# A graph network on one core: two norms handed to ScalarE, rows for the scatter summed by TensorE, a capture ring of 14 units

## The chip, the cores and the metric

One core of one Trainium2 chip runs the whole program. Its engines are named as in the profile: PE (TensorE), DVE (VectorE), ACT (ScalarE), POOL (GpSimd) and SP (SyncE, which here only issues DMAs). The metric is the device time of one execution in microseconds (us). The kernel before was timed three times.

## The reference, cut to what matters

There are 50000 nodes with 128 features, and 50000 edges sorted by their target node `dst`. A first network (three mean-aggregating layers) and a second one (two attention layers over the edges) are each added to their input:

```python
h = maximum(layernorm(x), 0)
x = x + L0(h, src, dst, ...)
h = maximum(layernorm(x), 0)
x = x + L1(h, node_vec, edge_weight, edge_attr_64, (src, dst), ...)

# L0, three times (the first two times followed by relu(layernorm(h, g, b))):
agg = segment_sum(h[edge_src], edge_dst);  h = ((agg + h) / (deg + 1)) @ W + b

# L1, twice:
k_j = k[src] + e;  v_j = v[src] + e         # e = concat(cos(rel_t * Wt + bt), msg) @ We
attn = segment_softmax(einsum(q[dst], k_j) / sqrt(C), dst)
out = segment_sum(attn * v_j, dst) + x @ Wskip + bskip
```

## The kernel before

The edges lie on the 128 partitions in order of `dst`, 392 to a partition, and are worked on in 56 *units* of J = 7 edges per partition, so that a unit is a tile of 128 x 896 float32 (448 KB). A segment sum is a scan along the partition: for each of the seven columns of 128 features, `row = before * cont + row` (one DVE `scalar_tensor_tensor` each); `lastf` then keeps the last edge of each node, and nodes without edges fill the slots that are left. All tables between stages are in DRAM in this edge order, and rows of source nodes are fetched by POOL's indirect DMAs, seven of 128 rows each per unit.

`build` runs seventeen phases, each a block in which every engine has its own instruction stream, ordered by semaphores, with a barrier behind each: setup, indices, `first_phase` (norm and first weights), `sage_phase(1)` (layer 1, which also computes the edge embeddings), `sage_phase(2)` (layer 2), `resid_phase` (residual and second norm), and for each attention layer `score_phase`, `softmax_phase`, `weighted_phase`. Short fix phases stand between them: they mend the segments that run over a partition's end. For this the scan's rows must be read where a partition's first segment ends, so POOL saves each finished half of the ring R by an indirect DMA that drops all rows but those wanted. This is the *capture*. With RING = 8 the ring has 8 units, a capture takes CHUNK = 4 of them, and a stage has 14 captures.

What sets the order of work in the stages that the change touches:

- POOL issues the gathers of unit u into R[u % RING] once DVE has finished unit u - RING + 1 (semaphore `xe`), and at every CHUNK-th unit first a capture, and waits for its landing before the next unit. This is the loop from L821 in `sage_phase` and from L1258 in `resid_phase`.
- DVE works in iterations k: scan, selection of last rows (L917, L1333) and addition (L919, L1335) of unit k, statistics of units k or k-1, and the multiplication by the inverse deviation of unit k-2 (L951, L1346).
- ACT takes the squares, the square root (L987, L1377), the copies out of PSUM (L994, L1003, L1012, L1385, L1393), and in layer 1 the sine (L1021) and the edge embeddings (L1038). Sine and root are in different tables: ahead of L987 and of L1021 the profile has an ACT_TABLE_LOAD.
- SP issues loads three units ahead and the stores, in one fixed order per iteration; a wait in it holds all that follows. In layer 1 the embeddings go from tile E, a ring of EB = 4 units, to DRAM (L868).
- In the last stage, `weighted_phase(1, out)`, DVE weighs the values (L1805), adds the skip product out of PSUM to x1 (L1815), scans (L1824), selects (L1834), adds (L1836), and POOL scatters the unit's rows to the output (L1745), seven DMAs of 128 rows. A unit's tile C is one of four.

The waits in question, in the root's and the normalisation's place in layer 2:

```python
            def deviation(u):
                act.wait_ge(s["ve"], u + 1)
                if u >= 2:
                    act.wait_ge(s["nm"], u - 1)
                act.activation(sd[:, u % 2, :], ve[:, u % 2, :], ACT.Sqrt).then_inc(s["sd"], 1)
```

## Time and profile before

| | us |
|---|---|
| median of 3 runs (lowest, highest) | 4859.37 (4853.61, 4865.46) |
| the profiled execution | 4870.35 |
| its span in the profile | 4868.6 |

The stages in the span, read from the first and last instructions of each: setup and indices 0 to 350, first 350 to 889, layer 1 889 to 1516, layer 2 1531 to 2113, residual 2129 to 2756, scores 2771 to 3304, softmax to 3364, weighted 3364 to 3655, scores 3667 to 4201, softmax to 4261, weighted with scatter 4261 to 4857; the gaps are fix phases.

How to read it: each instruction has a line of the kernel, an engine and the tiles it writes and reads (out<-in). Busy time is the union of an engine's instructions; idle time is put down to what ended it. "issue" is idle time in which the engine waited for nothing that the profile shows. For POOL an indirect DMA's busy time is the making of its descriptors, not the transfer.

### The profile page before, as it was taken

The page shows a single profiled execution, that of the slowest core. Times are in us where ns is not written, and L with a number is a line of the kernel's source. Part 1 is how long each engine was busy: PE and PEld are TensorE (multiplying, and loading weights), DVE is VectorE, ACT ScalarE, POOL GpSimd, SP SyncE. Part 2 cuts the span into 40 slices and gives each one's busy share as a digit, 9 for nine tenths or more (in the row PEclk, how much of TensorE's full clock was granted, in tenths as well). Part 3 has the DMA queues.
Part 4 walks back from the last instruction along what each step waited for, and adds up shares of the span by engine and source line. Part 5 has one row for each costly group of instructions (what it writes and reads, how often), then busy time and mean ns, then how long its engine had stood idle before and what let it go on. Part 6 is the DMA issues. An engine that isn't in the chain of part 4 may idle for free. (4 is left out here: it accounts for less than half of the span.)

```text
span 4868.6 us, 50687 instructions
## 1 busy us (share of the span) xinstructions
PE 3188.5 (65%) x13590; PEld 2125.1 (44%) x13590; DVE 3641.1 (75%) x7455; ACT 1760.9 (36%) x4721; POOL 2935.4 (60%) x2865
## 2 busy tenths in 40 slices
PE   1817778488883666637778688882886888365552
PEld 0205556366663444424444344442663444254441
DVE  5968889699993888857777366668994676777773
ACT  0006777588883555534444311111440111011110
POOL 0017777576663777757777477770006777267776
PEclk9958999799997555557777677786886787665555
DMA  3117787577774777757777466663995766265552
GB/s 119 39 47 225 254 259 256 171 251 247 249 238 136 229 234 234 227 169 270 260 270 268 169 201 201 204 192 140 378 339 171 210 202 196 75 232 182 182 183 76
DMA packets 542130, 995.91 MB, mean 205 GB/s; under 512 B 148367, under 2 KB 302807, under 8 KB 540782
## 3 DMA queue, kind: packets, MB, share of 16 engines
q1 hardware_dynamic: 442870, 805.40, 49.9%
q0 software_dynamic: 98976, 187.28, 13.4%
q8 instruction: 110, 1.80, 0.2%
q14 instruction: 174, 1.43, 0.1%
HBM read 544.99 MB, written 585.83 MB: 232 GB/s over the span
## 5 line engine op out<-in xcount | busy, mean ns | idle before, releaser
L1685 PE MATMUL psB<-w,hsT 128*128 128x256 f32 x1568 | 566.8, 488 | 0.0
L1745 POOL DMA_INDIRECT out<-C,node_i x392 | 424.9, 1084 | 228.4 <-issue 117.0
L1620 DVE TENSOR_TENSOR KV<-psB,E 128x512 f32<-128x512 f32 x448 | 277.1, 620 | 326.4 <-PE psB L1685 326.2
L1267 POOL DMA_INDIRECT R<-t,gl_i x392 | 437.6, 1116 | 122.9 <-issue 117.0
L830 POOL DMA_INDIRECT R<-t,gl_i x392 | 409.9, 1046 | 122.8 <-issue 116.8
L582 POOL DMA_INDIRECT R<-in_x,xidx_i x392 | 390.1, 995 | 147.9 <-issue 119.3
L830 POOL DMA_INDIRECT R<-t,src_i x392 | 387.0, 987 | 149.1 <-issue 114.9
L1554 POOL DMA_INDIRECT H<-hx,gl_i x392 | 387.0, 987 | 119.6 <-issue 119.3
L1554 POOL DMA_INDIRECT H<-c,gl_i x392 | 385.1, 982 | 119.5 <-issue 119.2
L1660 ACT ACTIVATE hsT<-psA 128x512 f32<-128x512 f32 x224 | 115.0, 543 | 920.3 <-PE psA L1671 918.3
L1070 PE MATMUL psA<-ident,X 128*128 128x128 f32 x784 | 164.9, 373 | 399.9 <-DVE X L951 287.3
L1685 PEld LDWEIGHTS psB<-w,hsT 128*128 128x128 f32 x1568 | 321.0, 230 | 147.9 <-issue 81.8
L913 DVE SCALAR_TENSOR_TENSOR R<-R,cont 128x128 f32<-128x128 f32 x782 | 276.1, 353 | 130.1 <-DMA R<-t,gl_i 95.2
L1878 ACT ACTIVATE hT<-psA 128x512 f32<-128x512 f32 x224 | 115.1, 543 | 596.5 <-PE psA L1907 594.3
L1920 PE MATMUL psB<-w,hT 128*128 128x128 f32 x1568 | 326.6, 368 | 0.0
L1083 PE MATMUL psB<-w,hT 128*128 128x128 f32 x1568 | 314.4, 357 | 0.0
L1429 PE MATMUL psB<-w,hT 128*128 128x256 f32 x784 | 313.6, 531 | 0.0
L1070 PEld LDWEIGHTS psA<-ident,X 128*128 128x128 f32 x784 | 123.5, 189 | 429.8 <-DVE X L951 302.2
L1920 PEld LDWEIGHTS psB<-w,hT 128*128 128x128 f32 x1568 | 272.7, 260 | 63.9 <-issue 53.0
L1671 PE MATMUL psA<-ident,H 128*128 128x128 f32 x784 | 147.0, 345 | 224.3 <-DMA H<-c,gl_i 113.4
L1083 PEld LDWEIGHTS psB<-w,hT 128*128 128x128 f32 x1568 | 262.4, 251 | 63.3 <-issue 63.0
L1824 DVE SCALAR_TENSOR_TENSOR R<-R,cont 128x128 f32<-128x128 f32 x782 | 275.0, 352 | 17.9
(392 smaller groups left out, 7661.2 us busy)
## 6 DMA issues: line engine op xcount, KB each, us to landing
t<-O SPq DMA_DIRECT2D x112, 448.0 KB
edge_emb<-E SPq DMA_DIRECT2D x112, 448.0 KB
E<-edge_emb SPq DMA_DIRECT2D x112, 448.0 KB, 5.1
vj<-KV SPq DMA_DIRECT2D x112, 448.0 KB
V<-vj SPq DMA_DIRECT2D x112, 448.0 KB, 6.3
t<-O SPq DMA_DIRECT2D x56, 462.0 KB, 2.8
xe<-R SPq DMA_DIRECT2D x56, 448.0 KB
t0e<-O SPq DMA_DIRECT2D x56, 448.0 KB, 3.5
```

Of the source, the lines that this page charges most:

```text
L582: nc.gpsimd.indirect_dma_start(R[:, u % ring, j, :], None, x[:, :], bass.IndirectOffsetOnAxis(st.xidx_i[:, t:t + 1], 0)).then_inc(rows_in[ ...
L830: nc.gpsimd.indirect_dma_start(R[:, u % RING, j, :], None, table[:, :], bass.IndirectOffsetOnAxis(index[:, t:t + 1], 0)).then_inc(rows_in[ ...
L913: own.mark(nc.vector.scalar_tensor_tensor(row, before, st.cont[:, t:t + 1], row, ALU.mult, ALU.add))
L1070: ins = nc.tensor.transpose(psA[:, 2 * (u % slots) + h, j * P:(j + 1) * P], X[:, u % NB, (lo + j) * P:(lo + j + 1) * P], st.ident[:, :])
L1083: ins = nc.tensor.matmul(bank[:, j * P:(j + 1) * P], hT[:, u % 2, (lo + j) * P:(lo + j + 1) * P], st.w[layer][:, :], start=False, stop=(j ...
L1267: nc.gpsimd.indirect_dma_start(R[:, u % RING, j, :], None, st.t2[:, :], bass.IndirectOffsetOnAxis(st.gl_i[:, t:t + 1], 0)).then_inc(rows_i ...
L1429: ins = nc.tensor.matmul(bank[:, j * 2 * P:(j + 1) * 2 * P], hT[:, u % 2, (lo + j) * P:(lo + j + 1) * P], st.w4[:, 0, 2 * P:4 * P], start= ...
L1554: nc.gpsimd.indirect_dma_start(H[:, v % KB, j, :], None, table[:, :], bass.IndirectOffsetOnAxis(st.gl_i[:, t:t + 1], 0)).then_inc(rows_in[ ...
L1620: nc.vector.tensor_tensor(KV[:, v % VB, lo:lo + n, :, :], psB[:, b, 0:n * 2 * P].rearrange("p (j c d) -> p j c d", c=2, d=P), E[:, v % QB, ...
L1685: ins = nc.tensor.matmul(bank[:, j * 2 * P:(j + 1) * 2 * P], hsT[:, v % 2, (lo + j) * P:(lo + j + 1) * P], st.w4[:, conv, 0:2 * P], start= ...
L1745: nc.gpsimd.indirect_dma_start(out[:, :], bass.IndirectOffsetOnAxis(st.node_i[:, t:t + 1], 0), C[:, u % OB, j * P:(j + 1) * P], None, boun ...
L1920: ins = nc.tensor.matmul(bank[:, j * P:(j + 1) * P], hT[:, u % 2, (lo + j) * P:(lo + j + 1) * P], weights, start=False, stop=(j == n - 1))
```

## The change

- RING becomes 14, so CHUNK is 7: eight captures a stage instead of fourteen, of 49 edges a partition instead of 28. POOL may run up to 13 units ahead of the scan, and a capture needs the scan of five units before the one gathered next, where it needed two.
- Layer 1: EA has 3 buffers, E 2 (XB), where both had 4. Every second unit ACT takes the sine ahead of the root.
- Layer 2: the multiplication by the inverse deviation goes from DVE (one operation of 896 columns) to ACT (seven Copy activations with a scale, in place). DVE's reciprocal moves ahead of the next unit's sums and waits for the root and, from unit 2 on, for ACT's normalisation of two units before.
- Residual: DVE takes the statistics by `bn_stats` (seven of 128 columns) and puts mean and variance together from them; ACT computes relu(x * rs + shift) in seven activations from A into C. The reduce, the subtraction of the mean and the multiplication leave DVE, the seven Squares leave ACT. ACT's and SP's loops get one iteration longer.
- The last stage is a phase of its own, `scatter_phase`. DVE scans; ACT selects the last rows (seven Copy activations with `lastf` as scale, into RL); PE adds them in PSUM to the skip product by a matmul with the identity; DVE adds x1 out of PSUM into C, two units behind the scan. POOL scatters as before.
- `weighted_phase` keeps only the first attention layer's part.

```diff
-RING = 8
+RING = 14
...
-    LB, OB, NB, AHEAD, EB, VB = 4, 4, 4, 3, 4, 4
+    LB, OB, NB, AHEAD, EB, XB, VB = 4, 4, 4, 3, 3, 2, 4
...
-            E = sb("E", [P, EB, 2, J, P])
+            E = sb("E", [P, XB, 2, J, P])
...
@@ sage_phase, DVE @@
+            def inverse(u):
+                dve.wait_ge(s["sd"], u + 1)
+                if not embed and u >= 2:
+                    dve.wait_ge(s["nm"], u - 1)
+                nc.vector.reciprocal(rs[:, u % 2, :], sd[:, u % 2, :]).then_inc(s["rs"], 1)
+                dve.wait_ge(s["rs"], u + 1)
...
             for k in range(NU + 6):
+                if not embed and 2 <= k < NU + 2:
+                    inverse(k - 2)
                 if k < NU:
                     sums(k)
                 if 1 <= k <= NU:
                     variance(k - 1)
                     own.wait()
-                if 2 <= k < NU + 2:
-                    dve.wait_ge(s["sd"], k - 1)
-                    own.link(nc.vector.reciprocal(rs[:, k % 2, :], sd[:, k % 2, :]))
+                if embed and 2 <= k < NU + 2:
+                    inverse(k - 2)
                 if 1 <= k <= NU:
                     variance_of_mean(k - 1)
-                if 2 <= k < NU + 2:
+                if embed and 2 <= k < NU + 2:
                     normalise(k - 2)
                     dve.wait_ge(s["nm"], k - 1)
...
@@ sage_phase, ACT @@
                 if u >= 2:
-                    act.wait_ge(s["nm"], u - 1)
+                    act.wait_ge(s["rs"], u - 1)
                 act.activation(sd[:, u % 2, :], ve[:, u % 2, :], ACT.Sqrt).then_inc(s["sd"], 1)
+
+            def normalise(u):
+                act.wait_ge(s["rs"], u + 1)
+                act.wait_ge(s["sq"], u + 1)
+                for j in range(J):
+                    x = X[:, u % NB, j * P:(j + 1) * P]
+                    ins = act.activation(x, x, ACT.Copy, scale=rs[:, u % 2, j:j + 1])
+                ins.then_inc(s["nm"], 1)
...
+                if not embed and 2 <= k < NU + 2:
+                    normalise(k - 2)
                 if k < NU:
                     squares(k)
                 if 1 <= k <= NU:
-                    deviation(k - 1)
-                    if embed:
+                    if not embed:
+                        deviation(k - 1)
+                    elif k % 2:
+                        deviation(k - 1)
                         encode(k - 1)
+                    else:
+                        encode(k - 1)
+                        deviation(k - 1)
...
@@ resid_phase, DVE @@
-                own.link(nc.vector.tensor_reduce(total[:, u % 2, :], a, AX.X, ALU.add))
...
-                nc.vector.scalar_tensor_tensor(wide(C[:, u % CB, :]), per_row(total[:, u % 2, :]), -1.0 / P, a,
-                                               ALU.mult, ALU.add).then_inc(s["mean"], 1)
-
-            def normalise(u):
-                c = wide(C[:, u % CB, :])
-                nc.vector.scalar_tensor_tensor(c, c, 0.0, per_row(rs[:, u % 2, :]), ALU.max, ALU.mult
-                                               ).then_inc(s["nm"], 1)
+                for j in range(J):
+                    own.mark(nc.vector.bn_stats(stats[:, j, :], a[:, j, :]))
+
+            def variance(u):
+
+                me, qe, mo, qo = (stats[:, :, k] for k in (1, 2, 4, 5))
+                own.wait()
+                own.mark(nc.vector.tensor_tensor(apart[:, :], me, mo, ALU.subtract))
+                own.mark(nc.vector.tensor_tensor(total[:, u % 4, :], me, mo, ALU.add))
+                own.link(nc.vector.tensor_tensor(both[:, :], qe, qo, ALU.add))
+                own.link(nc.vector.scalar_tensor_tensor(apart[:, :], apart[:, :], P / 4.0, apart[:, :],
+                                                        ALU.mult, ALU.mult))
+                if u >= 2:
+                    dve.wait_ge(s["sd"], u - 1)
+                nc.vector.tensor_tensor(ve[:, u % 2, :], both[:, :], apart[:, :], ALU.add).then_inc(s["ve"], 1)
+
+            def inverse(u):
+                dve.wait_ge(s["sd"], u + 1)
+                if u >= 2:
+                    dve.wait_ge(s["nm"], u - 1)
+                own.link(nc.vector.reciprocal(rs[:, u % 2, :], sd[:, u % 2, :]))
+                nc.vector.scalar_tensor_tensor(shift[:, u % 2, :], total[:, u % 4, :], -0.5, rs[:, u % 2, :],
+                                               ALU.mult, ALU.mult).then_inc(s["rs"], 1)
+                dve.wait_ge(s["rs"], u + 1)
 
             for k in range(NU + 2):
+                if k >= 2:
+                    inverse(k - 2)
                 if k < NU:
                     sums(k)
...
+                    variance(k)
...
@@ resid_phase, ACT @@
+            def normalise(u):
+                act.wait_ge(s["rs"], u + 1)
+                if u >= CB:
+                    act.wait_ge(sc[u % CB], 16 * (u // CB))
+                    act.wait_ge(s["tp"], 2 * (u - CB) + 2)
+                for j in range(J):
+                    ins = act.activation(C[:, u % CB, j * P:(j + 1) * P], A[:, u % AB, j * P:(j + 1) * P], ACT.Relu,
+                                         scale=rs[:, u % 2, j:j + 1], bias=shift[:, u % 2, j:j + 1])
+                ins.then_inc(s["nm"], 1)
...
-            for k in range(NU + 4):
+            for k in range(NU + 5):
+                if 4 <= k < NU + 4:
+                    features(k - 4)
+                if k >= 5:
+                    products_out(k - 5)
+                if 2 <= k < NU + 2:
+                    normalise(k - 2)
                 if k < NU:
-                    squares(k)
...
+                    deviation(k)
```

The new `scatter_phase`, cut to what DVE, ACT and PE do for a unit (its `transposes`, `features` and POOL's scatter are those of before; the loads go in the order V, H, X1 of each unit). DVE runs `sums(k)` and `rows(k - 2)` in iteration k, ACT `features(k)` and `last_sums(k - 1)`; `sums` begins with the weighing and the seven scan steps follow; the last four lines are PE's, for each half of a unit behind its skip product:

```python
            def sums(u):
                dve.wait_ge(v_in[u % LB], 16 * (u // LB + 1))
                if u >= RING:
                    dve.wait_ge(s["rl"], u - RING + 1)
                    if u % CHUNK == 0:
                        dve.wait_ge(*captured(u // CHUNK - 2))
...
                ins.then_inc(s["scan"], 1)
                dve.wait_ge(s["scan"], u + 1)

            def rows(u):
                dve.wait_ge(x_in[u % XB], 16 * (u // XB + 1))
                if u >= OB:
                    dve.wait_ge(scat[u % OB].sem, gone[u % OB] + 16 * J * (u // OB))
                for h, (lo, n) in enumerate(HALVES):
                    dve.wait_ge(s["y"], 2 * u + h + 1)
                    part = slice(lo * P, (lo + n) * P)
                    ins = nc.vector.tensor_tensor(C[:, u % OB, part], psB[:, 2 * (u % 2) + h, 0:n * P],
                                                  X1[:, u % XB, part], ALU.add)
...
            def last_sums(u):
                act.wait_ge(s["scan"], u + 1)
                if u >= 2:
                    act.wait_ge(s["y"], 2 * (u - 2) + 2)
                for j in range(J):
                    t = u * J + j
                    ins = act.activation(RL[:, u % 2, j * P:(j + 1) * P], R[:, u % RING, j, :], ACT.Copy,
                                         scale=st.lastf[:, t:t + 1])
                ins.then_inc(s["rl"], 1)
...
                    pe.wait_ge(s["rl"], u + 1)
                    nc.tensor.matmul(bank[:, 0:n * P], st.ident[:, :], RL[:, u % 2, lo * P:(lo + n) * P],
                                     start=False, stop=True).then_inc(s["y"], 1)
```

## Rows read from the trace of the kernel before

**Rows 1.** the page, part 1: busy us (share of the span) and instructions, by engine

```profile
PE 3188.5 (65%) x13590; PEld 2125.1 (44%) x13590; DVE 3641.1 (75%) x7455; ACT 1760.9 (36%) x4721; POOL 2935.4 (60%) x2865
```

**Rows 2.** busy time by stage: us, five engines, PE clock, DMA share, GB/s

```profile
889.00:1516.00 627.00, 465.05 (x2464) 364.97 (x2464) 536.94 (x1064) 512.62 (x839) 401.15 (x406) 0.88 0.72 229
1531.00:2113.00 582.00, 335.48 (x1289) 250.36 (x1290) 455.59 (x784) 283.87 (x728) 424.90 (x406) 0.56 0.71 223
2129.00:2756.00 627.00, 455.49 (x1402) 257.33 (x1402) 455.28 (x728) 277.82 (x1176) 458.30 (x408) 0.72 0.73 248
3364.00:3655.00 291.00, 223.05 (x1289) 169.30 (x1289) 271.74 (x840) 116.36 (x224) 13.91 (x14) 0.87 0.95 357
4261.00:4857.00 596.00, 319.94 (x1290) 240.50 (x1290) 393.88 (x672) 59.46 (x112) 439.45 (x406) 0.57 0.53 174
```

**Rows 3.** residual stage, groups: busy us, mean ns, idle before and releaser

```profile
L1267 POOL DMA_INDIRECT R<-t,gl_i x392 | 437.6, 1116 | 122.9 <-issue 117.0 <-POOLq L67 3.7 <-DVE A L1335 1.8
...
L1330 DVE SCALAR_TENSOR_TENSOR R<-R,cont 128x128 f32<-128x128 f32 x391 | 138.3, 354 | 132.4 <-DMA R<-t,gl_i 120.2
L1369 ACT ACTIVATE SQ<-C 128x128 f32<-128x128 f32 x392 | 115.6, 296 | 334.2 <-DVE C L1341 334.2
...
L1341 DVE SCALAR_TENSOR_TENSOR C<-total,A 128x896 f32<-128x896 f32 x56 | 61.1, 1092 | 2.0
L1337 DVE TENSOR_REDUCE total<-A 128x7 f32<-128x896 f32 x56 | 60.8, 1086 | 1.9
...
L1252 POOL DMA_INDIRECT cap<-R,cap_i x14 | 19.1, 1366 | 12.2 <-DVE A L1335 8.3 <-issue 4.0
```

**Rows 4.** lines L1267 and L1745: ns min/median/max, first and last start

```profile
L1267 POOL DMA_INDIRECT R<-t,gl_i x392: 940/945/1862, 2129.8 to 2707.6; - x196
...
L1745 POOL DMA_INDIRECT out<-C,node_i x392: 982/982/1893, 4282.3 to 4842.9; - x196
```

**Rows 5.** timeline of the residual stage: start us, us, what

```profile
2413.78 0.94 POOL L1267 DMA_INDIRECT R<-t,gl_i  x1 [0.31 <-DVE A L1335]
...
2413.82 1.09 DVE L1337 TENSOR_REDUCE total<-A 128x7 f32<-128x896 f32 x1
2414.94 1.09 DVE L1341 SCALAR_TENSOR_TENSOR C<-total,A 128x896 f32<-128x896 f32 x1
2415.03 1.81 POOL L1267 DMA_INDIRECT R<-t,gl_i  x1 [0.30 <-issue]
```

**Rows 6.** groups of gathers in the score, layer-1 and layer-2 stages

```profile
L1554 POOL DMA_INDIRECT H<-hx,gl_i x392 | 387.0, 987 | 119.6 <-issue 119.3 <-PE psA L1671 0.3
...
L830 POOL DMA_INDIRECT R<-t,src_i x392 | 387.0, 987 | 149.1 <-issue 114.9 <-POOLq L67 30.0 <-DVE X L919 3.1
...
L830 POOL DMA_INDIRECT R<-t,gl_i x392 | 409.9, 1046 | 122.8 <-issue 116.8 <-POOLq L67 3.6 <-DVE X L919 1.8
```

**Rows 7.** last weighted stage, groups

```profile
L1745 POOL DMA_INDIRECT out<-C,node_i x392 | 424.9, 1084 | 228.4 <-issue 117.0 <-DVE C L1836 111.1 <-DMA out<-C,node_i 0.3
L1920 PE MATMUL psB<-w,hT 128*128 128x128 f32 x784 | 190.9, 414 | 0.0
...
L1734 POOL DMA_INDIRECT cap<-R,cap_i x14 | 14.6, 1041 | 4.3 <-issue 4.3
```

**Rows 8.** layer-1 stage, groups

```profile
L1021 ACT ACT_TABLE_LOAD x56 | 71.8, 1283 | 1.0
...
L962 DVE RECIPROCAL rs<-sd 128x7 f32<-128x7 f32 x56 | 11.3, 201 | 7.1 <-ACT sd L987 5.2
```

**Rows 9.** timeline of the layer-1 stage, SyncE's queue and ACT

```profile
1201.93 1.13 SPq L868 DMA_DIRECT2D edge_emb<-E  x2
...
1212.34 0.60 ACT L1038 ACTIVATE E<-psB 128x512 f32<-128x512 f32 x1 [1.09 <-PE psB L1107]
```

**Rows 10.** DMA issues: KB each, median us to landing

```profile
L<-t0e SPq DMA_DIRECT2D x56, 448.0 KB, 5.4
```

**Rows 11.** groups of the residual fix stage

```profile
L1490 DVE TENSOR_REDUCE ve<-SQ 128x1 f32<-128x128 f32 x1 | 0.3, 286 | 0.0
```

302 lines of the change are left out of this document (183 added, 119 removed).

## The prediction

> **What bounds the kernel now.** The page's first part says DVE 75%, PE 65%, POOL 60% busy [rows 1]: a mean over seventeen stages that barriers separate, each with a limit of its own. So the second view is busy time by stage [rows 2]. In the layer-1 stage DVE is busy 536.9 of 627 us and ACT 512.6; in the first weighted stage DVE has 271.7 of 291 us. In layer 2, the residual stage and the last weighted stage no engine is above 79% busy, and there the third view, groups by line, decides. In the residual stage POOL issues 392 row gathers of mean 1.116 us, and before 384 of them it idles 0.3 us with "issue" as the cause, 117.0 us in all [rows 3]: POOL never waits for anyone, while DVE waits 120.2 us for the gathered rows. 392 x 1.116 + 117 + 13 captures x (1.366 + 0.30) = 576 us, and the gathers run from 2129.8 to 2707.6 [rows 4]: this stage is as long as POOL's instruction stream. The last weighted stage gives the same account: 392 x 1.084 + 117 + 13 x (1.041 + 0.30) = 559 us [rows 7] against 4282.3 to 4842.9 [rows 4].
>
> What makes a gather 1.116 us when the median is 0.945 [rows 4]? The timeline: DVE's L1341, which reads two SBUF operands of 896 columns, starts at 2414.94; the gather that starts at 2415.03 takes 1.81 us. Beside TENSOR_REDUCE (L1337, 2413.82), one operand, the gather at 2413.78 takes 0.94 [rows 5]. The excess over 0.945 is 392 x 0.171 = 67 us here, with four such DVE operations of 896 columns a unit (L1333, L1335, L1341, L1346): 0.30 us each. By the same division: score stage, one a unit, mean 0.987, 0.29 us each; layer 1, three, 0.987, 0.10; layer 2, four, 1.046, 0.18 [rows 6]; last weighted stage, three, 392 x (1.084 - 0.982) = 40 us, 0.24 [rows 4, 7]. So 0.10 to 0.30 us per operation is the band.
>
> **The change, part by part.** Times are against the profiled execution, 4870.35 us (span 4868.6); the median of the timed runs, 4859.37, lies 11 us lower, and I carry the differences over to it.
>
> *Residual stage.* Off DVE go the reduce (L1337) and the two 896-column operations L1341 and L1346 (1.09 us each, by the first's row [rows 3]); on come seven bn_stats of 128 columns, five tiny operations and one more at the inverse; ACT loses seven Squares with their accumulator reads and gets seven scaled Relus. Since POOL is the stage, DVE's own time does not count; two of four blocking operations going does. New stream: 392 x 0.945 = 370, plus issue 117, plus 7 captures (instead of 13 ahead of the last gather) x 1.34 = 9, plus the excess of the 112 operations left: 11 us at 0.10, 34 at 0.30. I take 26, nearer to this stage's own 0.30. That is 523 us, a gain of **54** (46 to 69; if the excess stays 67 whatever DVE does, 13).
> Is something else late then? The pace becomes 9.3 us a unit. DVE: seven scan steps 7 x 0.38 = 2.7, two operations 2.2, seven small ones at 0.2, as the reciprocal has [rows 8], 1.4, together 6.3, and bn_stats. No row shows that one. Nearest is TENSOR_REDUCE over 128 columns, 0.286 us [rows 11]; pipelined it could be 0.2, a two-pass form twice 0.286 = 0.57. I take 0.286: DVE needs 8.3 of 9.3 us. ACT: 278 us busy, and 392 Squares of 0.296 us with their accumulator reads give way to 392 Relus of about the same [rows 2, 3], so lower still. PE is unchanged at 455 us. DMA: 0.73 of 627 us is 458 us; in 570 us a share of 0.80, and the first weighted stage runs at 0.95 [rows 2]. ACT's loop gets one iteration longer, but the old end already lagged on products; I set the tail to 0 (-5 to +4).
> New waits: DVE's inverse(k-2) now stands ahead of sums(k) and waits for ACT's root and for the Relus of unit k-4, both a whole iteration or more old; A's reuse waits for Relus two iterations old. Behind them on DVE is everything, so they would show at once, but ACT is half idle.
>
> *Last weighted stage.* L1834 and L1836, both 896 columns with two SBUF operands, go: ACT scales the rows (seven copies), PE adds them through the identity, DVE adds x1 straight out of PSUM in two operations with one SBUF operand. Of three blocking operations the first (L1805) stays. Stream: 392 x 0.982 = 385, issue 117, 7 captures 9, excess 6 to 17, taken 13: 524 against 559, a gain of 35. DVE falls to about 5.5 us a unit; PE gets two matmuls of 512 and 384 columns, at four and three times the 0.414 us of a 128-column one 2.9 us a unit, 162 on top of 320 of some 560 us [rows 2, 7]; both below POOL's 9.4 us pace. The first scatter, now 21 us into the stage, needs three unit sums on DVE (4 us each) and two additions behind the first load: 17 to 22 us, taken 2 earlier. Captures are released by DVE's scan seven units ahead, none late. **37** (31 to 46).
>
> *Layer 2.* DVE loses L951's multiplication, ACT gets seven scaled copies (392 x at most 0.3 = 118 on 284 us of 582 [rows 2]). POOL is the stage here too: six captures fewer, 6 x 1.34 = 8 us; three of four blocking operations stay: 0 to 10 us, taken 2. At the end two units' normalisations stand in ACT's chain, 2 us each: 4 us back. **6** (-3 to +16).
>
> *Layer 1.* Order of sine and root: of 111 table loads at 1.283 us one per unit goes (one of the two groups of them: [rows 8]), 71 us of ACT. DVE waits for ACT once, 5.2 us at the very end [rows 8], and is otherwise back to back, so the 71 us lie beside DVE. If DVE's cover were gone they would be the gain; it isn't. What is left is part of that wait: **3** (0 to 8). The ring of E goes from 4 units to 2, that of EA to 3, which can only cost: see the rivals. The capture holds 49 columns of rows instead of 28; it is a descriptor job of the same 128 rows on POOL, its longer landing is covered by the seven gathers behind it (-1 to +2 a stage). First weighted stage: DVE-bound, DVE unchanged: 0.
>
> Sum: 54 + 37 + 6 + 3 = 100 us. 4870 - 100 = 4770 by the profiled execution, **4759** by the median.
>
> **A rule against it.** The Trainium skill (SBUF — State Buffer, "Who interferes with whom") says that a `tensor_tensor` takes only the read interface that DVE shares with GpSimd, while descriptor writing needs the write interface, and marks this as inferred; by it L1341 wouldn't slow a gather, and removing such operations would give nothing. Here the trace disagrees: the 1.81 us beside L1341 against 0.94 beside the reduce. The rival that follows is worked out without the page.
>
> **Rivals.**
> 1. *The excess is not DVE's doing* (or moves whole onto the operations left, since POOL falls into step with DVE). Then only captures and edges count: 13 in the residual stage, 8 + 2 in the last, 8 - 4 in layer 2, 3 in layer 1: 30 us, 4829. For it: the price per operation varies from 0.10 to 0.30. Against: rows 5. Chance 0.05.
> 2. *DVE becomes the bound of the residual stage.* It does when a bn_stats costs more than (9.3 - 6.3)/7 = 0.43 us. At 0.57 the pace is 10.3 us, 577 us, the stage gains nothing: 4813. Against: the operation has one input, like the reduce. Chance 0.06.
> 3. *The other side: E's ring of two stalls layer 1.* The two stores of a unit are issued at 1201.93, ACT's next copy into the ring at 1212.34 [rows 9]; from now on that copy needs exactly those stores landed, 10.4 us after issue. The unit takes (landing - 0.1) us if that is over 10.3; the kernel is slower than before from a growth of 100/56 = 1.8 us, a landing of about 12.2 us. At 14 us it would be 3.6 x 56 = 200 us, 4959. For it: two 448 KB stores right behind a third. Against: the 448 KB load of L, issued right behind those stores, lands in 5.4 us [rows 10], and ACT has the 1.28 us of the lost table load spare. Chance 0.05, of it 0.01 for a stall that just eats the gain.
> 4. *The phase falls well everywhere*: 0.10 us per operation, as in layer 1. Residual 69, last stage 31 + 11 + 2 = 44, layer 2 8 + 23 - 4 = 27, layer 1 3: 143 us, 4716. Chance 0.09.
>
> **How the numbers follow.** The forecast has 0.75; the ends of its terms add to 4720 and 4785, and with a tail or a phase worse than the terms allow its own range is 4728 to 4795. The range reaches up to rival 2, 4815, and down to 4725; rivals 1, 3 and 4 (0.19) stay out. Within 0.2% (10 us) of the old median nothing could be told from no change. Slower 0.04 (rival 3 without its milder form), same 0.02 (that form's 0.01, and 0.01 of the forecast's for a gain lost elsewhere), faster 0.94.
>
> **What would show it.** Right: gathers of the residual stage with mean near 1.01 us, first to last some 523 us, none of them waiting for DVE; scatters near 1.015 us; eight captures a stage; DVE in layer 1 back to back at 10.3 us a unit as before, ACT with 56 table loads and more idle time. Wrong: POOL waiting for DVE in the residual stage (rival 2); gathers still at 1.11 (rival 1); ACT's E copies in layer 1 waiting for the stores (rival 3). Above 4815 or below 4725 a stage has changed its bound.

## The result, and the profile after

The changed kernel takes 4811.85 us (median of 4 runs, 4806.68 to 4815.71) against 4859.77 for the kernel before: ratio 0.9901, 95% interval 0.9884 to 0.9918. It is faster, by 48 us or 1%, and the forecast was 100 us (4759). Its profiled execution took 4811.82 us (span 4810.1), right on its median, while that of the kernel before was 11 us above its own: by the two profiles the gain is 58.5 us. Of all executions reported below one is left out: one of the four of experiment 3's kernel took 5447 us, the other three 4762 to 4790.

Busy time by stage, the kernel after (columns as in [rows 2]; layer 1, layer 2, residual stage, last weighted stage):

```profile
892.00:1518.00 626.00, 466.73 (x2466) 363.77 (x2466) 536.61 (x1064) 442.28 (x784) 395.91 (x401) 0.88 0.72 230
1533.00:2137.00 604.00, 336.11 (x1290) 249.81 (x1290) 389.63 (x728) 396.50 (x1120) 442.19 (x401) 0.55 0.68 216
2153.00:2723.00 570.00, 427.16 (x1402) 247.80 (x1402) 395.85 (x1288) 313.24 (x784) 403.47 (x401) 0.75 0.79 274
4230.00:4797.00 567.00, 342.03 (x1512) 213.77 (x1512) 271.57 (x560) 168.83 (x504) 420.44 (x400) 0.82 0.55 184
```

The work moved as written: in layer 2 DVE went from 455.6 to 389.6 us and ACT from 283.9 to 396.5, in the residual stage DVE from 455.3 to 395.9, in the last one from 393.9 to 271.6. What the stages did is another matter. From first gather to the next stage's first gather (in the last, to the end of the span): residual stage with its fix-up 641.9 to 586.6 us, **-55.3**; from the first score stage after it to the end, which holds the last weighted stage, **-26.4**; layer 2 with its fix-up 597.8 to 619.9, **+22.1**, although DVE lost 66 us of work there; layer 1 -1.4; first stage, whose code is the same, +3.8; what lies ahead of it -1.3.

The groups of gathers (and scatters) of layer 2, the residual stage and the last stage, the kernel after (busy us, mean ns, idle before and its cause):

```profile
L830 POOL DMA_INDIRECT R<-t,gl_i x392 | 430.6, 1099 | 124.9 <-issue 117.5 <-POOLq L67 3.6 <-DMA cap<-R,cap_i 2.2
...
L1291 POOL DMA_INDIRECT R<-t,gl_i x392 | 394.0, 1005 | 124.8 <-issue 118.6 <-POOLq L67 3.7 <-DMA cap<-R,cap_i 2.1
...
L1948 POOL DMA_INDIRECT out<-C,node_i x392 | 412.6, 1053 | 224.8 <-issue 112.7 <-DVE C L2008 111.8 <-DMA out<-C,node_i 0.3
```

POOL waits for nobody in any of the three once the stage runs, as before (105.7 of the last row's 111.8 us "DVE C" are the wait ahead of the stage's first scatter, POOL having nothing to do in the softmax). Only the duration of one gather has changed: 1.116 to 1.005 us in the residual stage [rows 3], 1.084 to 1.053 in the last [rows 7], and 1.046 to **1.099** in layer 2 [rows 6]. 392 x 0.053 = 21 us more in layer 2; first gather to last grew by 17 (547.1 to 564.1), since fewer captures gave back 4, and what lies behind the last gather grew by 5. That is the 22.

Why a gather of layer 2 takes longer beside a DVE that has less to do is in the timeline. The kernel after, DVE and POOL, start us and duration (an addition of x, L936, is the last long instruction of each of DVE's iterations):

```profile
1708.34 1.09 DVE L917 TENSOR_TENSOR X<-R,lastf 128x896 f32<-128x896 f32 x1
1708.85 1.40 POOL L830 DMA_INDIRECT R<-t,gl_i  x1 [0.30 <-issue]
1709.47 1.09 DVE L919 TENSOR_TENSOR X<-X,L 128x896 f32<-128x896 f32 x1
1710.48 1.08 DVE L943 TENSOR_REDUCE ve<-SQ 128x7 f32<-128x896 f32 x1
1710.56 0.94 POOL L830 DMA_INDIRECT R<-t,gl_i  x1 [0.30 <-issue]
1711.59 0.17 DVE L946 SCALAR_TENSOR_TENSOR ve<-ve,eps_e 128x7 f32<-128x7 f32 x1
1711.67 1.09 DVE L936 TENSOR_TENSOR O<-O,V 128x896 f32<-128x896 f32 x1
1711.81 1.77 POOL L830 DMA_INDIRECT R<-t,gl_i  x1 [0.30 <-issue]
```

The same place of the kernel before:

```profile
1697.07 1.09 DVE L917 TENSOR_TENSOR X<-R,lastf 128x896 f32<-128x896 f32 x1
1697.16 1.82 POOL L830 DMA_INDIRECT R<-t,gl_i  x1 [0.30 <-issue]
1698.19 1.09 DVE L919 TENSOR_TENSOR X<-X,L 128x896 f32<-128x896 f32 x1
...
1700.65 1.08 DVE L951 TENSOR_TENSOR X<-X,rs 128x896 f32<-128x896 f32 x1
...
1701.76 1.14 DVE L936 TENSOR_TENSOR O<-O,V 128x896 f32<-128x896 f32 x1
1701.77 0.95 POOL L830 DMA_INDIRECT R<-t,gl_i  x1 [0.30 <-issue]
```

Read them as follows. A gather that starts inside L917 is held until L917 ends and then needs 0.82 us more (1708.34 + 1.09 + 0.82 = 1710.25, its end). So DVE's instruction, not POOL, sets when that gather ends, and everything behind it comes on a fixed beat: 0.30 us of issue, 0.95 us, 0.30 us. DVE's own instructions behind L917 are on a fixed beat too. The two meet again at L936, the addition of x, at the same distance in almost every unit. Before, with L951 between, the gather started 0.01 us behind L936 and took 0.95; it was L936 that lasted a little longer, 1.14 us instead of 1.09. Now L951 is gone, L936 comes earlier in that pattern, the gather starts 0.14 us behind it and takes 1.77. In layer 2 after, 43 of the 46 gathers that start near an L936 do so 0.1 to 0.2 us behind it, and their mean is 1.77 us. In the kernel before, 14 start up to 0.2 us ahead (0.945 us), 16 start 0.01 to 0.02 us behind (0.94 to 0.95), and 11 start 0.08 to 0.12 us behind (1.79 to 1.86). So L936 held 11 gathers before and 44 after, counting as held each that ended 0.8 us after it.

### The profile page after: what moved, and what is told of

Same layout as the page of the kernel before. It is cut to its first block and busy times, and to the rows that moved or that the text cites. A ratio compares the mean times of both kernels' runs of the same rounds, so it can differ in the third digit from the quotient of the medians.

```text
span 4810.1 us, 51880 instructions
## 1 busy us (share of the span) xinstructions
PE 3191.4 (66%) x13814; PEld 2093.2 (44%) x13814; DVE 3393.0 (71%) x7847; ACT 1946.6 (40%) x5057; POOL 2872.8 (60%) x2835
## 5 line engine op out<-in xcount | busy, mean ns | idle before, releaser
L1948 POOL DMA_INDIRECT out<-C,node_i x392 | 412.6, 1053 | 224.8 <-issue 112.7
L830 POOL DMA_INDIRECT R<-t,gl_i x392 | 430.6, 1099 | 124.9 <-issue 117.5
L1291 POOL DMA_INDIRECT R<-t,gl_i x392 | 394.0, 1005 | 124.8 <-issue 118.6
L913 DVE SCALAR_TENSOR_TENSOR R<-R,cont 128x128 f32<-128x128 f32 x782 | 276.2, 353 | 213.9 <-issue 142.9
L1106 PE MATMUL psB<-w,hT 128*128 128x128 f32 x1568 | 319.8, 362 | 158.7 <-ACT hT L1010 158.7
L1106 PEld LDWEIGHTS psB<-w,hT 128*128 128x128 f32 x1568 | 267.0, 255 | 223.7 <-ACT hT L1010 182.7
L1093 PE MATMUL psA<-ident,X 128*128 128x128 f32 x784 | 154.6, 356 | 260.8 <-ACT hT L1010 110.1
L753 PE MATMUL psB<-w,hT 128*128 128x128 f32 x1568 | 243.9, 298 | 0.0
L1639 DVE COPY_PREDICATED Q<-goes_on_i,Q 128x128 f32<-128x128 int32 x782 | 234.9, 300 | 8.2
L1355 DVE SCALAR_TENSOR_TENSOR R<-R,cont 128x128 f32<-128x128 f32 x391 | 138.8, 355 | 133.3 <-DMA R<-t,gl_i 110.5
L2008 DVE TENSOR_TENSOR C<-psB,X 128x512 f32<-128x512 f32 x112 | 69.9, 625 | 230.0 <-DMA out<-C,node_i 214.6
```

The costliest lines, as they stand in the source:

```text
L753: ins = nc.tensor.matmul(bank[:, j * P:(j + 1) * P], hT[:, i % 2, (lo + j) * P:(lo + j + 1) * P], st.w[0][:, :], start=False, stop=(j == n ...
L830: nc.gpsimd.indirect_dma_start(R[:, u % RING, j, :], None, table[:, :], bass.IndirectOffsetOnAxis(index[:, t:t + 1], 0)).then_inc(rows_in[ ...
L913: own.mark(nc.vector.scalar_tensor_tensor(row, before, st.cont[:, t:t + 1], row, ALU.mult, ALU.add))
L1093: ins = nc.tensor.transpose(psA[:, 2 * (u % slots) + h, j * P:(j + 1) * P], X[:, u % NB, (lo + j) * P:(lo + j + 1) * P], st.ident[:, :])
L1106: ins = nc.tensor.matmul(bank[:, j * P:(j + 1) * P], hT[:, u % 2, (lo + j) * P:(lo + j + 1) * P], st.w[layer][:, :], start=False, stop=(j ...
L1291: nc.gpsimd.indirect_dma_start(R[:, u % RING, j, :], None, st.t2[:, :], bass.IndirectOffsetOnAxis(st.gl_i[:, t:t + 1], 0)).then_inc(rows_i ...
```

## The experiments

Three theories were set against each other. **Theory A**: a gather is held by a long DVE instruction of two SBUF operands if, and only if, it starts more than some 0.1 us into it, for what is left of it; the unit's pattern repeats, so what an instruction costs depends on where the order of DVE's work puts it. **Theory B**: layer 2's loss comes from the longer ring or from the captures. **Theory C**: ACT, with 112 us more in layer 2, hands something over late. Kernels 1, 2, 6 and 7 shared one chip with the kernel before (4854.57 us), kernels 5, 8, 9 and 10 a second one (4854.52), kernels 3, 4, 11 and 12 a third (4884.06); times from different chips are compared by their ratios to the kernel before on the same chip. The changed kernel has 0.9901.

**1. Layer 2's normalisation back on DVE** (its inverse, too, goes back to its old place in the loop):

```diff
-                if not embed and 2 <= k < NU + 2:
-                    inverse(k - 2)          # DVE
...
-                if embed and 2 <= k < NU + 2:
+                if 2 <= k < NU + 2:
                     normalise(k - 2)        # DVE; ACT's normalise(k - 2) goes
```

> The changed kernel with one part undone: in layer 2 the multiplication by the inverse deviation goes back to DVE (one operation of 896 columns), the rest of the change stays, the ring of 14 too. Theory A (falling into step: DVE's addition of x, L936 before, now starts just ahead of a gather in nearly every unit and blocks it): gathers of layer 2 back to a mean near 1.05 us, first to last some 538 us instead of 562, kernel near 4790. Rival B (the ring of 14 or the longer captures cost layer 2 its time): gathers stay at 1.10 us, 560 us, kernel 4812. Rival C (ACT, with the normalisation on it, holds DVE up, and DVE the gathers): the mean gather is unchanged at 1.10 us but idle time of POOL that waits for DVE goes.

Measured: 4774.28 us, 0.9831 (0.981 to 0.9852); layer 2's gathers 1.027 us, first to last 532; A had expected 1.05 and 4790, so more came back than it said. One part of the change cost about 35 us (0.9901 - 0.9831 = 0.0070 of 4855), and B falls: ring and captures are those of the changed kernel. C, as it was written down, had the gathers stay at 1.10 us, and they did not; but since ACT's work was taken back here, its part is tested again by the next kernel, which leaves that work where it is.

**2. Two tiny instructions more on DVE**, ACT's work left as changed:

```diff
                 if not embed and k >= 6:
+                    for n in range(2):
+                        own.link(nc.vector.reciprocal(pad[:, n, :], st.inv_e[:, 0:J]))
                     with_x(k - 6)
```

> The changed kernel with two tiny reciprocals of 7 columns more on DVE in each unit of layer 2, ahead of the addition of x: 0.45 us of added work that moves this addition behind the start of the gather that it blocked. Theory A (falling into step): the kernel gets faster by adding work: excess of the gathers falls from 66 us to 30 to 45 us, layer 2 shorter by 20 to 35 us, kernel 4780 to 4792. Rivals B and C (ring, ACT): nothing changes or layer 2 grows by up to 0.45 x 56 = 25 us; 4812 to 4837.

Measured: 4774.75 us, 0.9833 (0.9815 to 0.985). 112 instructions without use, some 24 us of DVE time, made the kernel 33 us faster, 5 us more than A's range allowed. C falls with this, for ACT does here what it does in the changed kernel. The timeline of this kernel shows how:

```profile
1706.05 0.43 DVE L981 RECIPROCAL pad<-inv_e 128x7 f32<-128x7 f32 x2
...
1706.18 0.94 POOL L831 DMA_INDIRECT R<-t,gl_i  x1 [0.30 <-issue]
1706.51 1.09 DVE L937 TENSOR_TENSOR O<-O,V 128x896 f32<-128x896 f32 x1
1707.43 0.99 POOL L831 DMA_INDIRECT R<-t,gl_i  x1 [0.30 <-issue]
```

L937 (L936 before) comes 0.33 us behind a gather instead of 0.14 ahead of it. That gather is not held, and the next one starts with 0.17 us of L937 left.

**3 and 4. The dose: one such instruction, and four.**

> The changed kernel with one tiny DVE instruction (a reciprocal of 7 columns, into a tile nobody reads) ahead of layer 2's addition of x in every unit. In the changed kernel the gather starts 0.13 us after the addition in nearly every unit and is held to its end and 0.8 us on (1.77 us instead of 0.94). Theory A (the order of the two starts decides): the addition comes 0.21 us later, so the gather starts 0.08 us ahead of it and isn't held: layer 2's mean gather 1.00 to 1.03 us instead of 1.10, time 4770 to 4785, for 56 instructions more. Rival (in l2_shift the gain came from something else that two such instructions did, and goes with their number): half of that gain, 4792 or so.

> The same with four tiny instructions instead of two. Theory A: the addition comes 0.86 us later than in the changed kernel, the gather of before is past it by 0.73 us and the next one starts 1.25 us after that, so 0.52 us into the addition: it is held for the 0.57 us that are left, and lasts 1.40 us (gathers that start 0.5 to 0.6 us into such an instruction do in the traces so far). 45 to 50 units x 0.46 us = 21 to 23 us back of the 38 that two instructions gained: 4790 to 4803, layer 2's mean gather about 1.06. So the time goes down with one and two instructions and up again with four. Rival (more distance is simply more room): as with two, 4770 to 4780.

Measured: one, 4777.07 us (median of three), 0.9797 (0.9777 to 0.9816); four, 4815.95 us, 0.9862 (0.9842 to 0.9883). Down with one, up again with four, as A says and "more distance is more room" does not. The groups of layer 2's gathers, with one and with four:

```profile
L831 POOL DMA_INDIRECT R<-t,gl_i x392 | 395.4, 1009 | 123.6 <-issue 117.7 <-POOLq L67 3.6 <-DMA cap<-R,cap_i 1.4
```

```profile
L831 POOL DMA_INDIRECT R<-t,gl_i x392 | 421.7, 1076 | 124.1 <-issue 117.9 <-POOLq L67 3.6 <-DMA cap<-R,cap_i 1.7
```

and the timeline with four:

```profile
1713.43 0.90 DVE L981 RECIPROCAL pad<-inv_e 128x7 f32<-128x7 f32 x4
...
1713.56 0.94 POOL L831 DMA_INDIRECT R<-t,gl_i  x1 [0.30 <-issue]
1714.37 1.09 DVE L937 TENSOR_TENSOR O<-O,V 128x896 f32<-128x896 f32 x1
1714.81 1.47 POOL L831 DMA_INDIRECT R<-t,gl_i  x1 [0.31 <-issue]
```

Against what was expected (4770 to 4785, and 4790 to 4803) the times as they stand are inside with one and 13 us over with four; their ratios stand for 4756 and 4788 us on the first chip, 14 and 2 us under. This chip runs the kernel before 30 us slower, so neither comparison with the ranges is sure. Layer 2's own figures are as expected with one (1.009, 524 us first to last) and a little slower with four (1.076, 553 us), and the two kernels, on one chip, are 39 us apart. Some rows of these kernels' records, by how far behind the start of the addition of x a gather starts:

```
gather starts, us behind it    gathers, mean us       kernel
-0.8 to -0.6                   30,  0.95              four tiny instructions
-0.5 to -0.2                   48,  0.94              two
-0.3 to  0.0                   42,  0.94              one
 0.0 to  0.1                    5,  0.94              one
 0.1 to  0.2                   43,  1.77              changed kernel
 0.4 to  0.5                   37,  1.46              four
 0.7 to  0.8                    5,  1.11              two
 0.9 to  1.0                   36,  0.99              two
```

All held ones end 0.8 us after the addition ends (1.09 - 0.14 + 0.82 = 1.77; 1.09 - 0.44 + 0.82 = 1.47; the last two rows, by the same sum from 0.79 and 0.93, 1.12 and 0.98).

The kept traces place the margin more closely than theory A's 0.1 us. In the fourteen traces, over the five stages in which tensor_tensor of 896 columns stand beside gathers or scatters, all 542 that started up to 0.036 us behind the start of such an instruction took their free time (0.94 us a gather, 0.98 a scatter), and all 3070 that started 0.045 to 0.9 us behind it were held and ended 0.81 to 0.89 us after it.

The TENSOR_REDUCE, also 1.08 us long but with one operand, holds nothing: in the changed kernel 52 gathers start 0.07 to 0.20 us into layer 2's, and none takes more than 0.98 us. The residual stage's BATCH_NORM_STATS2 say less: 50 gathers start inside a row of seven and take 0.94 us, but nearly all lie where a tensor_tensor of that length would not show a hold either.

**5. The addition of x cut in seven**, in the same place:

```diff
-                nc.vector.tensor_tensor(O2[:, u % OB, :], O2[:, u % OB, :], V[:, u % VB, :], ALU.add
-                                        ).then_inc(s["tx"], 1)
+                for j in range(J):
+                    part = slice(j * P, (j + 1) * P)
+                    ins = nc.vector.tensor_tensor(O2[:, u % OB, part], O2[:, u % OB, part],
+                                                  V[:, u % VB, part], ALU.add)
+                ins.then_inc(s["tx"], 1)
```

> The changed kernel with one instruction cut up: layer 2's addition of x (one DVE instruction of 128x896 a unit, 1.09 us) as seven of 128x128 in the same place, more DVE time in all. Theory A (a gather that starts while a long two-operand instruction of DVE runs waits for the end of that instruction; one that starts ahead of it, or within 0.1 us, doesn't): a gather can then be held for no more than about 0.2 us, the 39 us that this instruction costs in layer 2 shrink to under 10, mean gather of layer 2 from 1.10 to 1.01 to 1.03 us, time 4774 to 4786. Theory C (ACT, busy with the normalisation now, hands O2 over late and that holds the stage up): no change, 4808 to 4816. If only the length of DVE's work counted, it would be slower, by up to 50 us.

Measured: 4769.3 us, 0.9819 (0.9802 to 0.9835), a little better than the range. Group and timeline:

```profile
L830 POOL DMA_INDIRECT R<-t,gl_i x392 | 393.0, 1003 | 125.0 <-issue 118.6 <-POOLq L67 3.6 <-DMA cap<-R,cap_i 2.5
...
1707.81 1.50 DVE L938 TENSOR_TENSOR O<-O,V 128x128 f32<-128x128 f32 x7
...
1707.94 0.97 POOL L830 DMA_INDIRECT R<-t,gl_i  x1 [0.30 <-issue]
```

The gather still starts 0.13 us behind the addition, and it takes 0.97 us instead of 1.77 (0.29, the length of the first piece, - 0.13 + 0.82 = 0.98), while DVE works 0.41 us longer. The place did not change, only the time for which one instruction holds on.

**6. The last stage's weighing cut in seven** in the same way:

```diff
-                nc.vector.tensor_tensor(split(R[:, u % RING, :, :]), split(V[:, u % LB, :, :]), ..., ALU.mult)
+                for j in range(J):
+                    ins = nc.vector.tensor_tensor(split(R[:, u % RING, j:j + 1, :]), ..., ALU.mult)
+                ins.then_inc(s["weigh"], 1)
```

> The changed kernel with the weighing of the scatter phase (one DVE operation of 896 columns with two operands in SBUF) cut into seven of 128 columns; the same work. If the operation's length sets what a scatter waits for: mean of the scatters from 1.053 down to 0.99 to 1.01 us, first to last 540 down to 516 to 525 us, kernel 4788 to 4797. If the sum of the time in such operations counts, whatever its pieces: about 1.05 us still, 4812. DVE gets about 1 us a unit longer and has the room (272 of 567 us busy).

Measured: 4793.41 us, 0.9868 (0.9845 to 0.9891). Its scatters:

```profile
L1948 POOL DMA_INDIRECT out<-C,node_i x392 | 391.5, 999 | 229.4 <-issue 117.0 <-DVE C L2010 112.1 <-DMA out<-C,node_i 0.3
```

Mean 0.999 us instead of 1.053, 520 us first to last instead of 541. In the last stage of the changed kernel the one long instruction left, the weighing (L1986), is what its scatters lose time to: it held 40 of them, for 26 us in all.

**7. The root first in every unit**, as before the change (111 table loads again):

```diff
-                    elif k % 2:
-                        deviation(k - 1)
-                        encode(k - 1)
                     else:
-                        encode(k - 1)
                         deviation(k - 1)
+                        encode(k - 1)
```

> The changed kernel with the order of sine and root in layer 1 as before (root first in every unit): 111 table loads instead of 56, 71 us more of ACT. My account (DVE is the bound of layer 1, ACT lies beside it): layer 1 within 3 us of the changed kernel's, kernel 4812 to 4816. Rival (the loads carried the stage, and something else ate their gain): slower by 10 us or more.

Measured: 4812.48 us, 0.9914 (0.9893 to 0.9935): no difference from the changed kernel that the intervals would show. The sine and root order is worth nothing here, since DVE covers it.

**8. The ring alone, on the kernel before** (14 units, 8 captures a stage, message and E rings of 3 and 2):

```diff
-RING = 8
+RING = 14
-    LB, OB, NB, AHEAD, EB, VB = 4, 4, 4, 3, 4, 4
+    LB, OB, NB, AHEAD, EB, XB, VB = 4, 4, 4, 3, 3, 2, 4
```

> The kernel before with one part of the change alone: the capture ring of 14 units (and the rings of message and E tiles cut to 3 and 2 to make room). Each of the four stages with captures then has 8 instead of 14. Theory of the sum (captures alone): six captures less in layer 2 (6 x 1.07 + 0.3 us each = 8), in the residual stage (6 x 1.37 + 0.3 = 10) and in the last one (6 x 1.04 + 0.3 = 8), nothing in layer 1, where DVE sets the pace: about 26 us less than the kernel before, 0.994 to 0.996. Theory of falling into step: the moments at which DVE's long two-operand instructions and the gathers start are shifted with it, so a stage may come out 10 to 25 us beside its share of this sum, in either direction, and its mean gather with it. Theory that the shorter ring of E tiles holds layer 1 up: layer 1 longer by over 10 us.

Measured: 4832.7 us (median of 10 runs, 4818 to 4852), 0.9951 (0.9935 to 0.9966). About 24 us of the change's 48 come with the ring. The captures alone were expected to give 26, and that this fits is partly luck: in the profiles layer 2's gathers went from a mean of 1.046 to 1.022 us (9 us) and the last stage's scatters from 1.084 to 1.073 (4 us), though not one instruction of DVE in these stages had changed. Layer 1 with its fix-up takes 642.5 us, 641.6 in the kernel before: no stall by E's ring.

**9. The residual stage undone**: the changed kernel, its ring of 14 too, with `resid_phase` as in the kernel before:

> The changed kernel with its residual stage as before the change (normalisation, squares' sum and the rest on DVE), the ring of 14 kept. The stage gave 55.3 us by the two profiles, of which six captures less are about 10. Expected: 45 us over the changed kernel, about 4857 (4845 to 4867), the stage's mean gather back from 1.005 to about 1.11 us and the other stages as in the changed kernel. Rival (the stage owes its gain to another phase of the gathers, not to the work taken off DVE): the stage keeps most of its gain, time below 4835.

Measured: 4852.09 us, 0.9987 (0.9975 to 0.9998), 42 us more than the changed kernel by the ratios, with 45 expected. Its gathers:

```profile
L1290 POOL DMA_INDIRECT R<-t,gl_i x392 | 437.6, 1116 | 122.9 <-issue 118.3 <-POOLq L67 3.7 <-DVE A L1358 0.9
```

The mean is back at 1.116, the figure of [rows 3] to the nanosecond, so the stage's gain, but for some 10 us of captures, is the work taken off DVE.

**10. Scan and selection interleaved**, in both layers and the residual stage (written short; each instruction still waits for the one whose result it reads):

```diff
-                    own.wait()
-                    own.mark(scalar_tensor_tensor(row, before, cont, row, MULT, ADD))
-                own.link(tensor_tensor(x, R, per_row(lastf), MULT))          # 128x896
-                tensor_tensor(x, x, L, ADD)                                  # 128x896
+                for j in range(J + 1):
+                    scalar_tensor_tensor(row j, row j-1, cont, row j, MULT, ADD)
+                    scalar_tensor_tensor(x column j-1, row j-1, lastf, L column j-1, MULT, ADD)
```

> The changed kernel with the scan of both layers and the residual stage interleaved column by column with what selects the last row of a node and adds the loaded tile: two instructions of 128x896 a unit (1.09 us each) become seven scalar_tensor_tensor of 128x128 in the waits between the scan's seven, so that DVE has about 1.2 to 1.9 us less a unit and none of these long instructions is left. Layer 1, bound by DVE (9.6 us busy a unit): 56 units x 1.2 to 1.6 = 65 to 90 us less, if ACT (442 us busy) and the gathers (529 us first to last) are no bound before that, else 50. Layer 2: the 18 us that L917 and L919 cost go, but the addition of x stays and may fall in or out of step: -40 to +10. Residual: 27 us of excess to about 10. Sum about 4710 (4690 to 4765). Rival (the interleaved instructions, each waiting on a semaphore, last longer than their turn in the scan: no DVE time saved): layer 1 unchanged, 4780 to 4815.

Measured: 4768.64 us, 0.9815 (0.9799 to 0.9832): faster than the changed kernel by 42 us, with 100 expected. Layer 1, where DVE sets the pace, gave 35 us (first gather to layer 2's first, 640 to 605). Layer 2 gave 24 us (619.9 to 595.7), its gathers 1.040 us instead of 1.099, but stayed above the 1.003 to 1.027 of kernels 1, 2, 3 and 5; the residual stage lost 11 us, 1.029 instead of 1.005. The timeline of layer 2 says what still holds a gather:

```profile
1709.83 0.35 DVE L923 SCALAR_TENSOR_TENSOR X<-R,lastf,L 128x128 f32<-128x128 f32 x1
1710.10 0.35 DVE L917 SCALAR_TENSOR_TENSOR R<-R,cont 128x128 f32<-128x128 f32 x1
1710.25 2.06 POOL L830 DMA_INDIRECT R<-t,gl_i  x1 [0.30 <-issue]
1710.36 0.35 DVE L923 SCALAR_TENSOR_TENSOR X<-R,lastf,L 128x128 f32<-128x128 f32 x1
1710.62 0.35 DVE L917 SCALAR_TENSOR_TENSOR R<-R,cont 128x128 f32<-128x128 f32 x1
1710.88 0.61 DVE L923 SCALAR_TENSOR_TENSOR X<-R,lastf,L 128x128 f32<-128x128 f32 x2
```

Short instructions whose times overlap, one starting every 0.26 us and lasting 0.35, hold a gather as one long one does: this one waits for the end of the row (1710.88 + 0.61 + 0.82 = 1712.31, its end), 2.06 us, longer than any beside one instruction. The seven tensor_tensor of kernels 5 and 6 follow each other every 0.20 us and last 0.29, so they overlap as well, and yet a gather gets in between. The scan's own scalar_tensor_tensor in the changed kernel, 0.35 us each but one every 0.39, held 15 gathers of layer 2, for 0.10 us each. So the form alone doesn't hold a gather through a row, nor does overlap alone; no run has tensor_tensor at the other's spacing, and what tells the two apart is not settled.

**11 and 12. The parts put together.** Both were meant to beat the changed kernel. Kernel best_a is the changed kernel with edits 5 and 6, and edit 10 in layer 1 alone; best_b has edit 10 in layer 2 too.

> Meant to beat both kernels: the changed kernel with layer 2's addition of x and the last stage's weighing each cut into seven instructions of 128x128 (tensor_tensor), and the scan interleaved with selection and addition in layer 1 alone. The sum of the single runs: 4812 - 43 (addition cut) - 19 (weighing cut) - 43 (layer 1: its first gather to layer 2's first gather 605 us in the run of inter, 640 in the changed kernel, and a little of the fix-up) = 4710 to 4715; range 4700 to 4730. Layer 2's gathers should stand at about 524 us first to last, the residual stage at 524, the last stage at 520.

> best_a with layer 2's scan interleaved too. In the trace of inter the fourteen scalar_tensor_tensor of a unit start 0.26 us apart and last 0.35, so that one runs at any time, and a gather that starts among them lasts up to 2.06 us: it waits for the end of the whole row as for one instruction. By that, layer 2's gathers have one held start of up to 1.2 us a unit instead of one of up to 1.09 (L917) or 1.09 (L919): 0 to 20 us slower than best_a. Rival (only the length of one instruction counts, as in the kernels with tensor_tensor cut in seven): the last excess of layer 2 goes and it is 5 to 15 us faster than best_a.

Measured: best_a 4728.59 us, **0.9696** (0.968 to 0.9712) of the kernel before on the same chip, 4707 us at the first chip's level and 2% below the changed kernel (expected: 4700 to 4730); best_b 4745.48, 0.9715 (0.9699 to 0.9731). Gathers of layer 2, best_a and best_b:

```profile
L830 POOL DMA_INDIRECT R<-t,gl_i x392 | 392.2, 1001 | 125.2 <-issue 118.3 <-POOLq L67 3.6 <-DMA cap<-R,cap_i 2.7
```

```profile
L830 POOL DMA_INDIRECT R<-t,gl_i x392 | 411.7, 1050 | 124.8 <-issue 118.3 <-POOLq L67 3.6 <-DMA cap<-R,cap_i 2.6
```

The two intervals of the ratios overlap, so by the times alone best_b is not shown to be slower; the gathers (1.050 us, 19 us more over the stage) say that the interleaved form costs layer 2 the upper end of the 0 to 20 us that were expected.

## Why the prediction was wrong

Its unit of account was the *blocking operation* at a mean price. The trace of the kernel before can be asked the other way round: by which instruction was each gather held, and what did the gathers that it held lose against a free one?

```
                        kernel before          changed kernel
layer 2   L917          29 held,  11.8 us      50 held,  19.6 us
          L919          17,       15.1          3,        2.6
          L936          11,        9.6         44,       36.4
          L951           0,        0            (gone)
residual  L1333         44,       17.1         51,       17.3   (L1358)
          L1335          7,        6.3          3,        2.7   (L1360)
          L1341         43,       37.0          (gone)
          L1346         40,        4.2          (gone)
```

Counted are gathers that ended 0.8 us after the instruction. What is left of the excess, under 4 us a stage, is the scan's.

- **What bounds each stage**: right. In layer 2, the residual and the last stage the gathers or scatters run from end to end with POOL waiting for no one, before and after.
- **Residual stage, 54 us**: right in the sum, with luck in the price. Measured 55.3; gathers first to last 523.7 us with 523 forecast, mean 1.005 with 1.01. The four operations were priced alike, 0.30 us each; in the table L1341 alone has 37 of the 67 us and L1346 4. The two that went had 41 together, just what the sum had taken off. A bn_stats lasts 0.279 us and a row of seven 1.45, since they overlap, against the 0.286 each that were taken, and DVE is no bound. One part of the gain is the captures (10 us by kernel 8's numbers), the rest DVE's operations (kernel 9).

```profile
L1363 DVE BATCH_NORM_STATS2 stats<-A 128x6 f32<-128x128 f32 x392 | 81.3, 279 | 1.9
```

- **Layer 2, 6 us: the step that failed.** It was "three of four blocking operations stay: 0 to 10 us, taken 2": the price of an operation was taken to be a mean, to which each adds its share. It is an event: a gather that starts 0.14 us behind the start of an operation pays 0.83 us, one that starts 0.01 us behind it nothing. L951, which went, had held no gather at all. Without it L936 holds 44 instead of 11, L917 more and L919 fewer; where 6 us less were forecast 22 more came, 28 us apart. The rows held the pieces of the beat, an issue gap of 0.3 us and a gather of 0.94 [rows 5]; whether a sum from them would have placed L936 within the few hundredths of a us that decide is not shown. Fewer captures gave 4 us here instead of the 8 of the sum.
- **Last weighted stage, 37 us**: right in its other parts (8 captures, start 16 us into the stage instead of 21), but 26.4 came. The failed term is again the price: the one operation left, L1986, holds 40 scatters and costs 26 us, and 6 to 17 was given to it. The same operation (L1805) had held 16 scatters for 10.5 us in the kernel before. Kernel 6 confirms it: cut in seven, 18 us (4812 to 4793) come back.
- **Layer 1, 3 us**: right (1.4). 56 table loads instead of 111, ACT at 442 us, DVE at 536.6 as before and the stage as long as DVE's work; kernel 7 confirms that the loads are covered.
- **The offset.** The differences of the profiled executions were carried over to the median, but that of before was 11 us above its median and that of after on its own. The kernel before runs from 4848 to 4866 us on one chip. Part of this may be the same falling in and out of step, as the first stage suggests: with the same code, on one chip, its 392 gathers took 508, 513, 525 and 529 us in four kernels' profiles, of mean 0.992, 1.003, 1.035 and 1.045. In the slowest of them its L642 and L659 hold 99 gathers, for 39 us. How much of the 11 us is due to this is open; the kernel before has a single profile.
- **The rivals.** None of the four came as a whole. The first one had the mechanism in a half-sentence ("moves whole onto the operations left, since POOL falls into step with DVE"): that is what layer 2 shows, the last stage in part, and the residual stage not at all. It was dropped for [rows 5], which show the price and not the place. Nor do these rows show that a reduce holds nothing: the gather at 2413.78 starts 0.04 us ahead of it, where a tensor_tensor holds nothing either; the 52 gathers inside layer 2's reduce do show it. The second rival (DVE as the bound) did not come. The third (E's ring) is refuted by kernel 8 and by the changed kernel's stores into edge_emb, which land in 4.2 us (median), not 12.
- **The range.** 4812 us lies inside 4725 to 4815, but by luck: that end had been kept for the second rival, a residual stage that gains nothing, and it was layer 2 and the last stage that fell short.
- **The page.** What the Trainium skill (SBUF — State Buffer, "Who interferes with whom") infers, that a `tensor_tensor` takes only the read interface and descriptor generation needs the write interface, would have such an instruction hold no gather. For these gathers it does not hold: in kernels 2 to 5 moving the addition of x by 0.2 to 0.9 us, or cutting it, brings layer 2's mean gather from 1.099 us down to between 1.003 and 1.076. Which part of a gather is held, the writing of its descriptors or the reading of its row numbers (`gl_i`, a tile in SBUF), no run separates.

52 us were missing: 28 in layer 2, 10 to 11 in the last stage and as much by the offset of the profiled run, and 3 in the rest.

## What to carry to other kernels

Where GpSimd issues row gathers from end to end, a long DVE instruction with two SBUF operands costs what is left of it when a gather starts inside it, and little or nothing otherwise: look in the timeline where the gathers start against each such instruction, unit after unit, before you price its removal or that of its neighbour. Work taken off an engine that isn't the bound can cost time by moving the rest. Cutting such an instruction into 128-column tensor_tensor pieces takes most of the luck out of it (by the profiles 21 us in one stage and 40 in another, for 0.4 us more DVE time a unit); rows of interleaved scalar_tensor_tensor, one every 0.26 us, do not.

## What was not expected of the hardware

- The margin is sharp: over the fourteen traces, every gather or scatter that started less than 0.036 us behind the start of a tensor_tensor of 128x896 ran free, and every one that started 0.045 to 0.9 us behind it was held. Of the free ones at L936 in the kernel before, 16 that started 0.01 to 0.02 us behind took 0.94 to 0.95 us, and it was the DVE instruction that lasted 1.13 to 1.14 us instead of 1.09.
- A held gather ends 0.82 us after the instruction that held it (a scatter 0.85), and so takes on DVE's beat; from there both engines run on fixed times, and the pattern repeats: 43 times in the 56 units of layer 2.
- Overlapping short scalar_tensor_tensor, one every 0.26 us, made a gather last 2.06 us; beside single instructions of 896 columns the longest in layer 2 was 1.87.
- The 55 table loads of 1.283 us that the change took off ACT had cost nothing, beside a busy DVE (kernel 7).
